# First image's rows of the last expert by products of ones from SBUF, and the class token's V subtracted on the way out of PSUM

## The edit

Last expert: its rows stay in SBUF (`ys_last`) as well as being stored. After the first expert VectorE builds matrices of ones, `hit` (which row of the last expert a token of the first image, or a class token, takes) and `keep` (which tokens take theirs from an earlier expert). GpSimd gathers the rows of earlier experts during the last one; TensorE turns `hit` at the start of the last expert, multiplies the gathered rows by `keep` at its end, and adds the product of `hit` with `ys_last` in the next block. The sync engine no longer waits for the stores before the block ends; GpSimd waits for them before it fetches the second image. The high and low parts of the attention's weights are made in another order, GpSimd's share last.

Class token's V: it is written to HBM and read back, spread over 128 partitions, for each image; VectorE subtracts it as it empties V. The units are reordered so that both V tiles fall to VectorE, and the second is computed ahead of the transposes of the probabilities.

```diff
-        attn1_weights = [(wkv1..., wkv), (wq1..., wq), (wo1..., wo)]
+        attn1_weights = [(wq1..., wq), (wo1..., wo), (wkv1..., wkv)]
...
-                for slot in range(2):
-                    sp.wait_ge(y_out[slot], 32 * (E // 2 + 1))
                 sp.wait_ge(in_order, 16 * 4 * TPB)
...
+                        pool.wait_ge(y_out[0], 32 * (E // 2 + 1))
+                        pool.wait_ge(y_out[1], 32 * (E // 2))
+                        for t in range(TPB):
+                            nc.gpsimd.indirect_dma_start(yrow[:, t, :], None, ybuf[0:LAST, :], bass.IndirectOffsetOnAxis(ahead_slot[:, t:t + 1], 0)).then_inc(gath[t], 16)
...
+                def places():
+
+                    dve.wait_ge(in_order, 16 * 4 * TPB)
...
+                    for n, t in ((P, 0), (P, 1), (B, TPB)):
+                        for m in range(MT):
+                            nc.vector.tensor_scalar(hit[0:n, t, MR * m:MR * m + MR], count_up[0:n, 0:MR], float(MR * m), place_in[0:n, t:t + 1], ALU.add, ALU.is_equal).then_inc(j["hit"], 1)
...
+                def turn_hits():
+
+                    pe.wait_ge(j["hit"], 3 * MT)
+                    for m, to in enumerate((bank[2][:, 0:ROWS], bank[5][:, 0:ROWS], bank[2][:, ROWS:2 * ROWS])):
+                        for t in range(TPB):
+                            nc.tensor.transpose(to[0:MR, P * t:P * t + P], hit[:, t, MR * m:MR * m + MR], ident)
+                    for m in range(MT):
+                        ins = nc.tensor.transpose(bank[5][0:MR, ROWS + B * m:ROWS + B * m + B], hit[0:B, TPB, MR * m:MR * m + MR], mat("ident", B)[:, 0:B])
...
+                def kept_rows():
...
+                    for t in range(TPB):
+                        pe.wait_ge(gath[t], 16)
+                        nc.tensor.matmul(joined_at[t], keep[:, t, :], yrow[:, t, :], start=True, stop=False)
...
+                pe.wait_ge(y_ready, 2 * E)
+                for at, n, to in ((0, P, joined_at[0]), (P, P, joined_at[1]), (ROWS, B, joined_cls)):
+                    for m in range(MT):
+                        ins = nc.tensor.matmul(to, hit_t[:, m, at:at + n], ys_last[:, m, :], start=False, stop=(m == MT - 1))
+                    ins.then_inc(j["joined"], 1)
                 turn_rows(0, 0)
...
-        UNIT = [("q", 0), ("k", 0), ("q", 1), ("k", 1), ("v", 0), ("v", 1), ("q", 2), ("k", 2), ("q", 3), ("k", 3)]
+        UNIT = [("q", 0), ("k", 0), ("q", 1), ("k", 1), ("v", 0), ("q", 2), ("v", 1), ("k", 2), ("q", 3), ("k", 3)]
...
+                sp.wait_ge(g["oc"], 1)
+                sp.dma_start(class_v, oc[:, :]).then_inc(g["oc_out"], 16)
+                sp.wait_ge(g["oc_out"], 16)
+                for b in range(2):
+                    sp.dma_start(vcls[b][:, :], class_v[b].partition_broadcast(P)).then_inc(vcls_in[b], 16)
...
+                    if UNIT[u][0] == "v":
+                        dve.wait_ge(vcls_in[slot], 16 * (b // 2 + 1))
+                        nc.vector.tensor_tensor(to, of, vcls[slot][:, :], ALU.subtract).then_inc(s["even_out"], 1)
...
-                            product(kvbank[:, u % 2, :], ..., k == 0, False)
-                        nc.tensor.matmul(kvbank[:, u % 2, :], pick[slot][:, :], ocl[:, :], start=False, stop=False)
-                        ins = nc.tensor.matmul(kvbank[:, u % 2, :], pick[slot][:, :], och[:, :], start=False, stop=True)
+                            ins = product(kvbank[:, u % 2, :], ..., k == 0, k == KD - 1)
...
                         if c == 0:
                             unit(b, slot, 5, False)
+                            unit(b, slot, 6, False)
...
                         turn_probs(b, c, first)
                         if c == 0:
-                            unit(b, slot, 6, False)
                             unit(b, slot, 7, False)
```

More of the change, by code:

```diff
@@ L193, in vit_tower_kernel @@
         ybuf = nc.dram_tensor("expert_out", [SLOTS, D], F32, kind="Internal").ap()
+        class_v = nc.dram_tensor("class_v", [B, INNER], F32, kind="Internal").ap()
         bias_rev = nc.dram_tensor("bias_rev", [H1, 2 * ROWS], F32, kind="Internal").ap()
@@ L1253, in vit_tower_kernel @@
         wkv = [a[:, :, :].rearrange("p (k a) d -> p k (a d)", k=KD) for _, a in spare]
-        attn1_weights = [(wkv1[:, :, :], wkv), (wq1[:, :, :], wq), (wo1[:, :, :].rearrange("p (k a) d -> p k (a d)", k=KD), wo)]
+        attn1_weights = [(wq1[:, :, :], wq), (wo1[:, :, :].rearrange("p (k a) d -> p k (a d)", k=KD), wo), (wkv1[:, :, :], wkv)]
         l1_high, l1_low = sem("l1_high"), sem("l1_low")
         gath = [sem(f"gathered{t}") for t in range(NTC)]
+        LAST = (E - 1) * CAP
+        HEAD = ROWS + B
+        count_up = sb("count_up", [P, P], scope=scope)
+        place_in = sb("place_in", [P, TPB + 1], scope=scope)
+        ahead = sb("ahead", [P, TPB + 1], scope=scope)
+        ahead_slot = sb("ahead_slot", [P, TPB + 1], U32, scope=scope)
+        keep = sb("keep", [P, TPB, P], scope=scope)
+        keep_cls = sb("keep_cls", [B, B], scope=scope)
+        hit = sb("hit", [P, TPB + 1, MT * MR], scope=scope)
+        hit_t = yrow[0:MR, 9:13, :].rearrange("p t d -> p (t d)")[:, 0:MT * HEAD].rearrange("p (m n) -> p m n", m=MT)
+        ys_last = yrow[0:MR, 13:16, :]
+        joined_at = (bank[2][:, 0:D], bank[5][:, 0:D])
+        joined_cls = bank[1][0:B, 0:D]
+        j = {n: sem("j_" + n) for n in "count_ps count place ahead keep hit turned hit_t kept joined".split()}
         def fetch(t):
@@ L1305, in expert @@
                     whole = (MT - 1) * MR
-                    sp.dma_start(ybuf[bass.ds(e * CAP, whole), :].rearrange("(t p) d -> p t d", p=MR), ys[slot][:, 0:MT - 1, :]).then_inc(y_out[slot], 16)
-                    sp.dma_start(ybuf[bass.ds(e * CAP + whole, last_rows), :], ys[slot][0:last_rows, MT - 1, :]).then_inc(y_out[slot], 16)
+                    rows = ys_last if last else ys[slot]
+                    sp.dma_start(ybuf[bass.ds(e * CAP, whole), :].rearrange("(t p) d -> p t d", p=MR), rows[:, 0:MT - 1, :]).then_inc(y_out[slot], 16)
+                    sp.dma_start(ybuf[bass.ds(e * CAP + whole, last_rows), :], rows[0:last_rows, MT - 1, :]).then_inc(y_out[slot], 16)
                 for e in range(E):
                     expert(e, e % 2, 0, e == 0, e == E - 1)
-                for slot in range(2):
-                    sp.wait_ge(y_out[slot], 32 * (E // 2 + 1))
                 sp.wait_ge(in_order, 16 * 4 * TPB)
@@ L1323, in expert @@
                     else:
-                        w, parts = attn1_weights[0]
-                        pool.wait_ge(l1_high, 1)
+                        pool.wait_ge(in_order, 16 * 4 * TPB)
+                        pool.wait_ge(j["ahead"], 2)
+                        pool.wait_ge(y_out[0], 32 * (E // 2 + 1))
+                        pool.wait_ge(y_out[1], 32 * (E // 2))
+                        for t in range(TPB):
+                            nc.gpsimd.indirect_dma_start(yrow[:, t, :], None, ybuf[0:LAST, :], bass.IndirectOffsetOnAxis(ahead_slot[:, t:t + 1], 0)).then_inc(gath[t], 16)
+                        nc.gpsimd.indirect_dma_start(xcls[:, :], None, ybuf[0:LAST, :], bass.IndirectOffsetOnAxis(ahead_slot[0:B, TPB:TPB + 1], 0)).then_inc(gath[NT], 16)
+                        w, parts = attn1_weights[2]
+                        pool.wait_ge(l1_high, 3)
                         low_part(nc.gpsimd, w, parts[0], parts[1]).then_inc(l1_low, 1)
@@ L1343, in _ @@
                 nc.vector.tensor_copy(b1t[:, :], bank[5][:, 0:E * KF]).then_inc(s["b1t"], 1)
+                dve.wait_ge(j["count_ps"], 1)
+                nc.vector.tensor_copy(count_up[:, :], bank[2][:, 0:P]).then_inc(j["count"], 1)
+                def places():
+                    dve.wait_ge(in_order, 16 * 4 * TPB)
+                    at, at_cls = back[:, :, 0, 0].bitcast(U32), back_cls[:, 0:1].bitcast(U32)
+                    nc.vector.tensor_scalar(place_in[:, 0:TPB], at, 1.0 - LAST, None, ALU.add).then_inc(j["place"], 1)
+                    nc.vector.tensor_scalar(place_in[0:B, TPB:TPB + 1], at_cls, 1.0 - LAST, None, ALU.add).then_inc(j["place"], 1)
+                    nc.vector.tensor_scalar(ahead_slot[:, 0:TPB], at, LAST - 1.0, None, ALU.min).then_inc(j["ahead"], 1)
+                    nc.vector.tensor_scalar(ahead_slot[0:B, TPB:TPB + 1], at_cls, LAST - 1.0, None, ALU.min).then_inc(j["ahead"], 1)
+                    dve.wait_ge(j["place"], 2)
+                    nc.vector.tensor_scalar(ahead[:, 0:TPB], place_in[:, 0:TPB], 1.0, None, ALU.is_lt).then_inc(j["place"], 1)
+                    nc.vector.tensor_scalar(ahead[0:B, TPB:TPB + 1], place_in[0:B, TPB:TPB + 1], 1.0, None, ALU.is_lt).then_inc(j["place"], 1)
+                    dve.wait_ge(j["count"], 1)
+                    for n, t in ((P, 0), (P, 1), (B, TPB)):
+                        for m in range(MT):
+                            nc.vector.tensor_scalar(hit[0:n, t, MR * m:MR * m + MR], count_up[0:n, 0:MR], float(MR * m), place_in[0:n, t:t + 1], ALU.add, ALU.is_equal).then_inc(j["hit"], 1)
```

(99 more changed lines are left out.)

## What the kernel has to compute

```python
def _L0_ffn_ref(x, wg, W1, b1, W2, b2):
    ...
    slot = jnp.where(valid, top1 * capacity + rank, trash)
    buf = jnp.zeros((E * capacity + 1, D), dtype=x.dtype).at[slot].set(xf)
    eb = buf[:E * capacity].reshape(E, capacity, D)
    h = jax.nn.gelu(jnp.einsum('ecd,edf->ecf', eb, W1) + b1[:, None, :], approximate=False)
    y = jnp.einsum('ecf,efd->ecd', h, W2) + b2[:, None, :]
    yf = y.reshape(E * capacity, D)
    gathered = yf[jnp.minimum(slot, E * capacity - 1)]
    out_flat = jnp.where(valid[:, None], gathered, 0.0) * combine_w[:, None]
...
def _L1_attn_ref(x, Wq, Wkv, Wo, bo, rel_emb):
    q = x @ Wq
    kv = x @ Wkv
    k, v = jnp.split(kv, 2, axis=-1)
    ...
    attn = jax.nn.softmax(sim, axis=-1)
    out = jnp.einsum('bhij,bhjd->bhid', attn, v)
...
h = h + _L0_ffn_ref(_layernorm(h, axis=-1), ...)
h = h + _L1_attn_ref(_layernorm(h, axis=-1), ...)
```

## Where the time went without the edit

| what | value |
|---|---|
| median of three runs | 695.15 us |
| the profiled execution | 697.0 us, span 695.1 us |
| TensorE busy | 615.0 us, 88% of the span |
| VectorE busy | 491.2 us, 71% |
| ScalarE busy | 323.5 us, 47% |
| GpSimd busy | 181.5 us, 26% |

### Its profile

How to read it: one execution, slowest core, us unless ns; L and a number is a source line. 1 busy time by engine, 2 the same in 40 slices (tenths; PEclk the granted TensorE clock), 3 DMA queues, 4 the chain that set the end, 5 groups by cost and what they waited for, 6 DMA issues and landing times. The chain is left out here.

```text
span 695.1 us, 11367 instructions
## 1 busy us (share of the span) xinstructions
PE 615.0 (88%) x3833; PEld 501.5 (72%) x3833; DVE 491.2 (71%) x1465; ACT 323.5 (47%) x743; POOL 181.5 (26%) x188
## 2 busy tenths in 40 slices
PE   1868999999769999999278999999999779999997
PEld 0426677776469999999256778877887667888785
DVE  4587887767535555555468787788777759999786
ACT  0323433433344545455125555555555627666462
POOL 2212322232405555556356210111020130030000
PEclk9869999999789999999769999999999979999999
DMA  8008600000189545444112000000000000000001
GB/s 287 17 4 282 209 2 16 16 24 24 46 262 236 165 154 170 155 156 140 37 32 77 1 1 2 1 1 1 1 1 2 1 1 0 1 17 15 32 1 60
DMA packets 33386, 46.07 MB, mean 66 GB/s; under 512 B 3858, under 2 KB 26756, under 8 KB 33208
## 3 DMA queue, kind: packets, MB, share of 16 engines
q1 hardware_dynamic: 31736, 41.23, 18.8%
q0 software_dynamic: 1600, 4.21, 1.9%
HBM read 33.80 MB, written 9.50 MB: 62 GB/s over the span
## 5 line engine op out<-in xcount | busy, mean ns | idle before, releaser
L1862 ACT ACTIVATE prob<-sx,low 128x129 f32<-128x129 f32 (+1 forms) x128 | 56.9, 446 | 42.3 <-DVE low L1688 42.3
L1389 ACT ACTIVATE hraw<-kvbank,b1t 128x324 f32<-128x324 f32 x64 | 34.1, 532 | 53.3 <-PE kvbank L230 48.5
L228 PE MATMUL vkbank<-w2h,htl 128*108 128x256 f32 x192 | 54.3, 283 | 0.0
L229 PE MATMUL vkbank<-w2l,hth 128*108 128x256 f32 x192 | 53.8, 280 | 0.0
L230 PE MATMUL vkbank<-w2h,hth 128*108 128x256 f32 x192 | 53.8, 280 | 0.0
L1688 DVE CUSTOM_DVE_ANT_0 sx<-bank,toeplitz 128x129 f32<-128x129 f32 (+1 forms) x128 | 38.2, 356 | 16.8 <-PE bank L1968 16.8
L223 POOL TENSOR_TENSOR w1l<-w,w1h 128x2048 fp32r<-128x2048 f32 x7 | 32.4, 4623 | 67.8 <-ACT w1h L220 67.8
L228 PE MATMUL kvbank<-xeh,w1l 128*128 128x324 f32 x128 | 42.8, 335 | 2.6 <-POOL w1l L223 1.1
L2254 ACT ACTIVATE hq<-kvbank,shift 128x512 f32<-128x512 f32 x32 | 22.0, 687 | 47.0 <-PE kvbank L230 45.6
L220 DVE CAST hth<-hraw 128x324 fp32r<-128x324 f32 x64 | 33.6, 533 | 12.9 <-ACT hraw L1389 12.2
L229 PE MATMUL kvbank<-xel,w1h 128*128 128x324 f32 x128 | 40.5, 317 | 0.0
(11 more groups left out here) (473 smaller groups left out, 1943.2 us busy)
## 6 DMA issues: line engine op xcount, KB each, us to landing
w<-in_L_ffn_W SPq DMA_DIRECT2D x16, 1024.0 KB, 8.2
xe<-expert_in SPq DMA_DIRECT2D x8, 324.0 KB
expert_in<-zrow SPq DMA_DIRECT2D x10, 256.0 KB
w<-in_x SPq DMA_DIRECT2D x2, 1024.0 KB, 7.3
xrow<-hrow SPq DMA_DIRECT2D x4, 512.0 KB
w<-in_L_ffn_w SPq DMA_DIRECT2D x2, 1024.0 KB, 8.7
out<-xrow SPq DMA_DIRECT2D x8, 256.0 KB
expert_out<-ys SPq DMA_DIRECT2D x8, 216.0 KB
```

What stands on the lines that cost most here:

```text
L228: nc.tensor.matmul(to, wl, xh, start=start, stop=False)
L229: nc.tensor.matmul(to, wh, xl, start=False, stop=False)
L1389: nc.scalar.activation(hraw[:, m % RING, :], kvbank[:, m % 2, 0:MT * MR], ACT.Gelu, bias=b1t[:, bass.ds(e * KF + m, 1)]).then_inc(s["gelu" ...
L1862: ins = nc.scalar.activation(prob[:, h, at:at + n], sx[i][:, at:at + n], ACT.Exp, bias=low[:, i, t:t + 1], scale=-1.0, accum_out=total[slo ...
```

## Measured

Faster: a run takes 0.72% less time than it did.

The changed kernel takes 690.10 us (median of ten runs, 688.91 to 691.44) against 693.95 us for the kernel before in the same comparison (ten runs, 692.33 to 697.96): a ratio on record of 0.9928, 95% interval 0.9910 to 0.9946, or some 5 us (0.0072 of 694). That ratio is not the quotient of the two medians, which differ by 3.9 us (0.9945); the gain is 4 to 5 us.

The account below looks back on a forecast made before the run. The prediction took TensorE to bound the attention, and TensorE's idle 15.73 us before the first image to be reducible: 695.2 - 7 - 1.5 - 6.5 + 1.2 + 1 = 682.4 us. It predicted 682.5 us, range 677 to 689.

Parts of the forecast that it names:

- four terms: Whole kernel: join 7 us less, clock 1.5 less, attention 6.5 less, added work 1.2 and 1 us more.
- all on the bound: Attention: 32 picking products at 0.23 us of TensorE each, 7.4 us, all count; 6.5 us kept after VectorE's added load.
- the strongest way to the other side: Images and experts: VectorE sets the pace, first V tile waits for HBM, VectorE stalls behind first expert; ending at 698 us.
- the class token's V late: Images: V through HBM was forecast ready about when VectorE comes to it; the opposing case had the first V tile waiting.
- The join: Last expert to first image: stores and gather leave the path, some 8.5 us instead of 15.7, 7 us less.
- The clock: Between last expert and first image: with shorter gaps TensorE keeps part of the full clock, 1.5 us less.
- What is added: Experts: nine transposes ahead of the last, 1.2 us; some twenty small VectorE operations holding up the second, about 1 us.
- the part on the class token's V: Attention: picking products leave TensorE, VectorE takes over a V tile from ScalarE and stays below TensorE; 6.5 us less.

## Looking back

### Why the prediction was wrong

The forecast was 682.5 us, 12.7 us less than before, from four terms. The measured change is 4 to 5 us (690.10 us against 693.95; ratio 0.9928, 0.9910 to 0.9946), and 690.10 lies outside the range of 677 to 689. In what follows, the join is the part that adds the last expert's rows from SBUF, and the picking products are the two extra products for each V tile that subtracted the class token's V.

**The main cause.** In the two pairs of heads beside which the V tiles are computed, an image is bound by a loop through VectorE's and ScalarE's queues and not by the amount of TensorE's work, so the picking products that the change takes away were worth nothing. With these 32 products left out of the kernel before, and nothing else, the kernel took 694.74 us for 695.95 (ratio 0.9984, 0.9957 to 1.0010), and a steady image 23.87 us for 23.94, though TensorE had 0.92 us less to issue in it (0.64 us less of busy time: 116.00 us less 112.79, over five images). What bounds the other two pairs these runs do not show, as no picking product stands there; in the pair with the output projection, 7.89 of 23.94 us, TensorE was busy throughout.

**The step that failed.** "In the attention TensorE is the bound, 19.27 of 20 us busy beside VectorE's 16.05", and from it 7.4 us "all on the bound", counted as 6.5. The busy share was right, the inference was not. The engines run a ring for each pair of heads: TensorE's scores, VectorE's sum and minimum, four exponentials of ScalarE, ScalarE's copies, TensorE's weighted product, the next scores. In the pair beside the first V tile the ring took 5.08 us before and after. TensorE's units had been fitted into its gaps until none was left to see. In the trace of before ScalarE's copy and the product that waits for it stand like this:

```profile
460.75 0.47 ACT L1871 COPY pt<-vkbank 128x384 f32<-128x384 f32 x1
460.99 0.40 PE L1951 MATMUL kvbank<-och,pick 128*128 128x512 f32 x1
461.36 0.65 PE L1995 MATMUL bank<-pt,vrow 128*64 128x256 f32 x4
```

The copy ended at 461.22 and the product began 0.14 us later. That is not slack: with the picking products left out, TensorE had been idle for 0.44 us there, and the product still began 0.15 us behind the end of the copy (460.40 and 460.55). So in the kernel before, too, the copy started this product, and a busy TensorE hid it. Left out, the first tile's two products (0.46 us an image) turned into that wait. The second tile's two brought 0.07 us: from VectorE's first score operation of one pair to that of the next, the four pairs of an image took 5.81, 7.89, 5.15 and 5.09 us in the kernel before, and 5.74, 7.89, 5.15 and 5.08 without the products.

The Trainium skill, Perfetto Trace Analysis, section Identifying the Most-Contended Engine, says that the busy share of matmuls is not a good measure of how close a kernel is to its roofline, the most that the chip allows. How close this one is was not measured; what the runs show beside it is that at 97% busy (116.00 of 119.68 us) less work bought 0.35 us in five images. The same section would have the engine of highest occupancy optimized first, with TensorE's headroom judged by the busy share of its weight loads rather than of its matmuls; by that share TensorE (94.67 of 119.68 us, 79%) did not stand ahead of VectorE (94.15, 79%). The page's next section, Optimization Strategy, would have the gaps of an engine followed to what ends them. The trace agrees in part: the wait for ScalarE's copy shows as a gap, of 0.44 us, only once the picking products are out.

**A wait that the change brought in.** The images did not stay equal but became 0.33 us longer, 24.27 us. The first product of V with the probabilities waits for four emptyings on each of the two engines that empty PSUM, where three were enough before. Since both V tiles now fall to VectorE, ScalarE's fourth is a K unit that the product does not read. With this wait alone taken out of the changed kernel, the image fell to 23.69 us. Moving the V tiles to VectorE was therefore not the loss; the strongest way to the other side that I named, both V tiles making VectorE the pace, was not what happened. Nor was the class token's V late: its loads were issued at 352.85 us and landed within 3.8, and VectorE came to the first V tile at 359.07. That ScalarE's order sets the pace in the fourth pair, the one beside the first V tile, was shown by swapping two of its operations in the changed kernel: 24.01 us for 24.27, with no work changed.

**The join, right.** The forecast said 7 us less between the experts and the first image. The trace shows 15.73 us of TensorE's idle time replaced by 8.38 us from the last product to the transposes, 7.35 less; with the join alone, V left as it was, it was 8.37. Part of it is not the stores or the gather: in the trace of before VectorE finished splitting weights 0.7 us after the last product (the bias add began at 335.44, the product ended at 334.73), and with the new order of the weights it began 0.04 us after.

**The clock, wrong.** I expected shorter gaps to keep part of the full clock, worth 1.5 us. The step that failed is that full clock kept through the join would reach the first image's units. TensorE was granted full clock until 342.55 (1.00 of full speed, where the kernel before had 0.50 from 347 to 352), but fell to half within the next two microseconds, after a stretch in which it was busy 1.51 of 3.00 us. The first units ran at half clock as in the kernel before, from 353.39 to 358.67 there and from 345.40 to 350.58 here: 5.28 us and 5.18. In the four traces with the join (the changed kernel and three variants of it) they took 4.60 to 5.26 us, in the two without (the kernel before, and that without the picking products) 5.28, so the term was worth 0.3 us in the mean.

**What is added, near.** I counted 2.2 us. From one bias add to the next, the second expert took 18.90 us instead of 17.12 while VectorE built the matrices of ones. The third took 16.91, where the two traces without the join have 17.75 and 17.11, so how much it made up is open; the last took 16.37 to its last product for 15.37, with the transposes of `hit` ahead of it. Over the whole expert stage the four traces with the join show 138.42 to 139.62 us, the two without 137.42 and 137.72: 0.7 to 2.2 us more.

**The sum.** Join -7.35, experts about +1.5 (the mean of the four traces, 139.1, less that of the two, 137.6), the part on the class token's V (forecast at -6.5) near zero: five images at +0.33 us, and the last image 0.89 us shorter (22.51 for 23.40). That is about -5 us, and 4 to 5 were measured. With the join alone the kernel took 690.39 us and the ratio was 0.9927, the same as for the whole change (690.10, 0.9928).

The first two images took 49.65 us with the join alone and 51.46 with the whole change, one trace each. In the first image of the changed kernel TensorE waits twice where with the join alone it does not:

```profile
359.81 0.50 PE L229 MATMUL kvbank<-w2h,x2l 128*128 128x512 f32 x1 [1.22 <-DVE vrow L1759]
363.46 0.65 PE L2072 MATMUL bank<-pt,vrow 128*64 128x256 f32 x4 [0.62 <-ACT qk L1934]
```

The second is the surplus wait again. The first is for VectorE's emptying of the first V tile, which the changed kernel puts behind the next pair's scores; it began at 359.07, four microseconds after the tile's products had ended (354.60 and 0.40). The first image took 24.35 us for 23.32. The second took 27.11 us for 26.33, at a granted clock of 0.94 for 1.00; why the clock differed is open.

### What to carry to other kernels

An engine that is busy 97% of a stretch is the bound only if nothing else ends at the same time: before its work is priced at full value, read when the other engines deliver what its next instruction waits for. The start of that instruction behind the delivery (0.14 us here) is slack only as far as it exceeds the same distance where the engine is known to have waited (0.15 us); here nothing was left, and the cut could bring nothing at that place. A cheap way to know is to leave the work out and look at the period of the loop. And when work moves from one engine to another, every count that is waited for on both must be read again: one that is too high leaves the results as they are and shows only as a wait for something that the instruction does not read, half a microsecond an image here.

### What the runs showed of the hardware that I had not expected

VectorE's split of the query weights (128 x 1024, both inputs in SBUF) took 4.81 us in the kernel before, from 329.57, while GpSimd ran a like operation from 328.68 to 333.30. After the change, with GpSimd on gathers at that time, it took 1.21 us (the first two lines are from before, the last from after):

```profile
328.68 4.62 POOL L223 TENSOR_TENSOR w2l<-wkv,w2h 128x2048 fp32r<-128x2048 f32 x1 [6.16 <-ACT w2h L220]
329.57 4.81 DVE L223 TENSOR_TENSOR w1l<-wq,w1h 128x1024 fp32r<-128x1024 f32 x1 [1.60 <-ACT w1h L220]
...
327.87 1.21 DVE L224 TENSOR_TENSOR w1l<-wq,w1h 128x1024 fp32r<-128x1024 f32 x1
```

A small operation seems to have met the same: after the change the first one on the places (which row each token takes), two elements in each partition, took 1.55 us and ended (218.44) with GpSimd's weight split (213.78 to 218.40); the like operation on the clamped places behind it took 0.15. In all four traces with the join the first one ended 0.02 to 0.04 us behind GpSimd's split, whether it took 1.39 us or 2.45:

```profile
216.89 1.55 DVE L1373 TENSOR_SCALAR place_in<-back 128x2 f32<-128x2 uint32 x1 [0.82 <-DMA back<-back_pairs]
...
218.41 0.15 DVE L1375 TENSOR_SCALAR ahead_slot<-back 128x2 uint32<-128x2 uint32 x1
```

The Trainium skill, SBUF — State Buffer, section Who interferes with whom, says that a VectorE operation with two inputs in SBUF contends with a GpSimd operation that reads SBUF. The 4.81 us against 1.21 agree with it.
